# ViT tower on one core: a new order of ScalarE's first chunk copies and evacuations, and another stage order for image-row groups one and two

### What does this kernel compute?

```python
h = tok(x)                                  # x (128, 3, 224, 224) -> (128, 65, 128)
h = h + attn(layernorm(h))                  # gated attention with an EMA
h = h + ffn(layernorm(h))                   # 8 experts choose 1024 tokens each

def tok(X):      # 8 x 8 patches of 28 x 28 pixels, 3 planes
    patches = X.reshape(B, 3, 8, 28, 8, 28).transpose(0, 2, 4, 1, 3, 5).reshape(B, 64, 2352)
    tokens = einsum('bpi,hi->bph', patches, W) + b
    return concatenate([class_token, tokens], axis=1) * pos_embed

def attn(x):     # per patch position: the 128 images are the sequence
    value = relu(x @ Wv.T + bv)
    base = relu(ema(x) + x * omega) @ Wm.T + bm      # residual weight, qk, gate, intermediate
    attn = softmax((qk * w0 + b0) * s @ (qk * w1 + b1).T + rel_bias)
    h = relu(intermediate + (attn @ value * gate) @ Wh.T + bh)
    return layernorm(x + sigmoid(base0) * (h - x)) * ln_w + ln_b

def ffn(x):
    probs = softmax(x @ Wr, axis=0)
    vals, idx = top_k(probs.T, 1024)                 # per expert
    out_e = gelu(x[idx] @ W1 + b1) @ W2 + b2
    return zeros.at[idx].add(vals * out_e)
```

### Which lines change?

ScalarE copies chunk 0 before the weight evacuations, chunk 1 between the matrix weights and the token weights, and chunks 2 and 3 after them. Its `Exp` of the EMA constants moves behind the token weight evacuations, and so does the one evacuation that needs a late constant (`relb`), whose matmul TensorE now does last in the prologue under a count of its own. VectorE waits for the token weight alone before it rearranges it. For image rows 1 and 2, slots follow the list LATE: attention stages come earlier and all chunk copies, loads and shifts later in the slot, each chunk's copies together; and TensorE runs its token passes after stages V, L, D, I and Q only (FILL_LATE). Row 0 and rows 3 to 7 keep SLOT. Bodies that only moved in the file are left out below.

```diff
@@ -360,11 +360,17 @@
                 "w 2", "C 2 1", "L b", "C 2 2", "W 2", "C 3 0", "c a", "Y b", "C 3 3", "w 3", "C 3 1", "d a", "F a", "M b",
                 "D a", "I a", "C 3 2", "W 3", "v a", "Q b", "R b", "K 1"]
 
+        LATE = ["S b", "T a", "U b", "Z b", "P b", "N a", "K 0", "X a", "E a", "C 0 3", "w 0", "C 0 0", "C 0 1", "C 0 2",
+                "W 0", "O b", "A a", "H b", "C 1 3", "w 1", "C 1 0", "C 1 1", "C 1 2", "W 1", "V a", "J b", "L b", "c a",
+                "Y b", "C 2 3", "w 2", "C 2 0", "C 2 1", "C 2 2", "W 2", "d a", "F a", "M b", "D a", "I a", "v a",
+                "Q b", "R b", "C 3 3", "w 3", "C 3 0", "C 3 1", "C 3 2", "W 3", "K 1"]
+        LATE_ROWS = range(1, 3)
+
         def slot(i, u, a, b, tokens, more):
 
 
             keep = []
-            for entry in SLOT:
+            for entry in LATE if i in LATE_ROWS else SLOT:
                 s, *w = entry.split()
                 if s == "K":
                     if tokens and u == 1:
@@ -575,7 +581,7 @@
                 if k % 4 == 0 and begun(hy - 1):
                     pool.wait_ge(*pe_tok[k // 4].done(hy - 1))
                 if k == 4 and hy == 0:
-                    pool.wait_ge(*pe_pro.done(7))
+                    pool.wait_ge(*pe_pro.done(8))
                 for a in range(2):
                     pool.dma_start(area(slice(ROWS, KROWS), k // 4, a, m0, m0 + CCOL // 2),
                                  ST[EXTRA * a:EXTRA * a + EXTRA, n % 2, :, :, :]).then_inc(extras[n % 2].sem, 16)
@@ -662,131 +668,6 @@
             act.dma_start(lnb[:, :], bass.AP(ln_b.tensor, 0, [[0, 128], [1, D]])).then_inc(c_loaded.sem, 16)
 
 
-            act.wait_ge(*c_loaded.done(0))
-            act.activation(ema_t[:, 0:2, :], ema_in[:, 0:2, :], ACT.Exp, scale=-1.0).then_inc(pro_sig.sem, 1)
-
-            wt = WT[:, :, :].rearrange("p t k -> p (t k)")
-            evacs = [(VT[:, :], bank[5][:, 0:120]), (WvT[:, :], bank[5][:, 128:384]),
-                     (WmT[:, 0:4, :].rearrange("p k d -> p (k d)"), bank[6][:, :]),
-                     (WmT[:, 4, :], bank[7][:, 0:128]),
-                     (WhT[:, :, :].rearrange("p k d -> p (k d)"), bank[7][:, 128:384]),
-                     (relb[:, :], bank[7][:, 384:512])]
-            waits = [0, 0, 1, 2, 2, 2]
-            for (dst, src), w in zip(evacs, waits):
-                act.wait_ge(*pe_pro.done(w))
-                act.activation(dst, src, ACT.Copy).then_inc(pro_evac.sem, 1)
-            for n in range(4):
-                act.wait_ge(*pe_pro.done(3 + n))
-                act.activation(wt[0:KROWS, 512 * n:512 * n + 512], bank[n][0:KROWS, :], ACT.Copy)\
-                    .then_inc(pro_evac.sem, 1)
-            act.wait_ge(*pe_pro.done(7))
-            act.activation(wt[0:KROWS, 2048:2304], bank[4][0:KROWS, 0:256], ACT.Copy).then_inc(pro_evac.sem, 1)
-            act.activation(wt[0:ROWS, 2304:2432], bank[4][0:ROWS, 256:384], ACT.Copy).then_inc(pro_evac.sem, 1)
-            act.wait_ge(*consts_done.done(0))
-
...
@@ -804,9 +685,136 @@
                 if piece == C - 1:
                     ins.then_inc(copied.sem, 1)
 
-            for k in range(4):
+            def first_copy(k):
                 for piece in range(C):
                     stage_C(k, piece, 0)
+
+            def evacuate(n, dst, src):
+                act.wait_ge(*pe_pro.done(n))
+                act.activation(dst, src, ACT.Copy).then_inc(pro_evac.sem, 1)
+
+            wt = WT[:, :, :].rearrange("p t k -> p (t k)")
+            first_copy(0)
+            evacuate(0, VT[:, :], bank[5][:, 0:120])
+            evacuate(0, WvT[:, :], bank[5][:, 128:384])
+            evacuate(1, WmT[:, 0:4, :].rearrange("p k d -> p (k d)"), bank[6][:, :])
+            evacuate(2, WmT[:, 4, :], bank[7][:, 0:128])
+            evacuate(2, WhT[:, :, :].rearrange("p k d -> p (k d)"), bank[7][:, 128:384])
+            first_copy(1)
+            for n in range(4):
+                evacuate(3 + n, wt[0:KROWS, 512 * n:512 * n + 512], bank[n][0:KROWS, :])
+            evacuate(7, wt[0:KROWS, 2048:2304], bank[4][0:KROWS, 0:256])
+            evacuate(7, wt[0:ROWS, 2304:2432], bank[4][0:ROWS, 256:384])
+            act.wait_ge(*c_loaded.done(0))
+            act.activation(ema_t[:, 0:2, :], ema_in[:, 0:2, :], ACT.Exp, scale=-1.0).then_inc(pro_sig.sem, 1)
+            evacuate(8, relb[:, :], bank[7][:, 384:512])
+            first_copy(2)
+            first_copy(3)
+            act.wait_ge(*consts_done.done(0))
+
+            def copy(dst, src, done):
...
             run(act, {"C": stage_C, "T": stage_T, "X": stage_X, "E": stage_E, "F": stage_F, "D": stage_D, "I": stage_I,
                       "U": stage_U, "P": stage_P, "H": stage_H, "L": stage_L, "Q": stage_Q, "R": stage_R})
 
@@ -868,7 +876,6 @@
                 ins.then_inc(dve_pro.sem, 1)
                 dve.wait_ge(*dve_pro.done(steps[0] - 1))
 
-            dve.wait_ge(*c_loaded.done(0))
             dve.wait_ge(*w_loaded.done(0))
             wn = WN.rearrange("o (c p q) -> o q p c", c=C, q=PATCH)
             part = PATCH // 2
@@ -882,6 +889,7 @@
             last.then_inc(wp_ready.sem, 1)
 
 
+            dve.wait_ge(*c_loaded.done(0))
             dve.wait_ge(*pro_sig.done(0))
             chain(dve.tensor_scalar(ema_t[:, 0:2, :], ema_t[:, 0:2, :], 1.0, None, ALU.add))
             chain(dve.reciprocal(ema_t[:, 0:2, :], ema_t[:, 0:2, :]))
@@ -893,7 +901,7 @@
             chain(dve.tensor_tensor(ema_c[:, :], ema_t[:, 3, :], ema_in[:, 3, :], ALU.mult))
             chain(dve.tensor_scalar(ema_c[:, :], ema_c[:, :], EMA_SCALE, None, ALU.mult))
             chain(dve.tensor_scalar(nbv[:, :], nbv[:, :], -1.0, None, ALU.mult))
-            dve.wait_ge(*pro_evac.done(4))
+            dve.wait_ge(*pro_evac.done(0))
             chain(dve.tensor_scalar(derived[:, 0:1], vcol(R_QKW), QSCALE, None, ALU.mult))
             chain(dve.tensor_scalar(derived[:, 1:2], vcol(R_QKB), QSCALE, None, ALU.mult))
             chain(dve.tensor_tensor(derived[:, 2:3], vcol(R_BMX + 4), vcol(R_BH), ALU.add))
@@ -1324,9 +1332,7 @@
             last.then_inc(pe_pro.sem, 1)
             pe.transpose(bank[7][:, 0:128], WmN[:, 4, :], ident[:, :])
             for k in range(VC):
-                pe.transpose(bank[7][:, 128 + 128 * k:256 + 128 * k], WhN[:, 128 * k:128 * k + 128], ident[:, :])
-            pe.wait_ge(*c_loaded.done(0))
-            last = pe.matmul(bank[7][:, 384:512], flip, relN, start=True, stop=True)
+                last = pe.transpose(bank[7][:, 128 + 128 * k:256 + 128 * k], WhN[:, 128 * k:128 * k + 128], ident[:, :])
             last.then_inc(pe_pro.sem, 1)
             pe.wait_ge(*wp_ready.done(0))
             for n in range(4):
@@ -1336,6 +1342,9 @@
             for k in range(2):
                 pe.transpose(bank[4][0:KROWS, 128 * k:128 * k + 128], WP[:, 16 + k, 0:KROWS], ident[:, :])
             pe.transpose(bank[4][0:ROWS, 256:384], WP[:, 18, 0:ROWS], ident[:, :]).then_inc(pe_pro.sem, 1)
+            pe.wait_ge(*c_loaded.done(0))
+            pe.wait_ge(*pro_evac.done(4))
+            pe.matmul(bank[7][:, 384:512], flip, relN, start=True, stop=True).then_inc(pe_pro.sem, 1)
             pe.wait_ge(*pro_evac.done(11))
             pe.wait_ge(*consts_done.done(0))
 
@@ -1356,11 +1365,12 @@
 
 
             FILL = {"T": 4, "P": 1, "V": 3, "L": 5, "D": 1, "I": 4, "Q": 1}
+            FILL_LATE = {"V": 4, "L": 6, "D": 2, "I": 4, "Q": 3}
             FILL_CLS = {"T": 4, "X": 4, "V": 6, "D": 2, "I": 2}
             place = [0]
 
             def tokens_after(s, i, a, u):
-                n = PASSES if s == "end" else (FILL_CLS if a is CLS else FILL).get(s, 0)
+                n = PASSES if s == "end" else (FILL_CLS if a is CLS else FILL_LATE if i in LATE_ROWS else FILL).get(s, 0)
                 while n and place[0] < PASSES * (u + 1):
                     token_pass(place[0], i)
                     place[0] += 1
```

More of the change, by code:

```diff
@@ L662, in _, with stage_C @@
             act.dma_start(lnb[:, :], bass.AP(ln_b.tensor, 0, [[0, 128], [1, D]])).then_inc(c_loaded.sem, 16)
+            def stage_C(k, piece, hy):
+                if piece == C:
+                    return
+                n = CHUNKS * hy + k
+                if piece == 0:
+                    act.wait_ge(*load[n % RING].done(n // RING))
+                    if k % 4 == 0 and begun(hy - 1):
+                        act.wait_ge(*pe_tok[k // 4].done(hy - 1))
+                px = RAW[0:ROWS, n % RING, :].rearrange("p (m r q) -> p m r q", r=2, q=PATCH)
+                m0 = CCOL // 2 * (k % 4)
+                ins = act.activation(
+                    area(slice(0, ROWS), k // 4, piece, m0, m0 + CCOL // 2).rearrange("p m j r -> p m r j"),
+                    px[:, :, :, REST * piece:min(REST * piece + REST, PASSES)], ACT.Copy)
+                if piece == C - 1:
+                    ins.then_inc(copied.sem, 1)
@@ new lines, in first_copy @@
+            def first_copy(k):
+                for piece in range(C):
+                    stage_C(k, piece, 0)
```

(5 more changed lines are left out.)

### Where does the old version spend its time?

The page is one execution under the profiler, slowest core; times in us unless marked ns, Lnnn a source line. Parts: engine busy times, 40 slices in busy tenths (PEclk is TensorE's granted clock), DMA queues, the critical chain, the costliest instruction groups (busy, mean ns, idle before and its releaser), DMA issues.

```text
span 986.6 us, 9758 instructions
## 1 busy us (share of the span) xinstructions
PE 756.6 (77%) x2896; PEld 396.9 (40%) x2896; DVE 556.1 (56%) x1238; ACT 446.5 (45%) x730; POOL 477.7 (48%) x488
## 2 busy tenths in 40 slices
PE   0168489999999999999999995625128899788771
PEld 0123235544544554454445543414114455344330
DVE  0210157778778877877787777592687543231110
ACT  0634357656665775666566522321253132222220
POOL 2233444555545554645555322261110768888885
PEclk9778789999999999999999996856556799899896
DMA  9699998898889889888988111000010233343432
GB/s 224 155 207 212 199 208 203 195 217 192 207 196 218 195 206 218 198 191 200 217 191 197 49 31 34 21 12 11 22 14 1 47 53 63 63 66 63 66 38 27
DMA packets 135681, 126.39 MB, mean 128 GB/s; under 512 B 17605, under 2 KB 126013, under 8 KB 135501
## 3 DMA queue, kind: packets, MB, share of 16 engines
q1 hardware_dynamic: 113600, 91.27, 40.1%
q0 software_dynamic: 19488, 33.51, 18.0%
q10 hardware_dynamic: 2540, 0.99, 0.5%
HBM read 87.99 MB, written 12.98 MB: 102 GB/s over the span
## 4 chain that ended last, share of the span: by engine, by line
PE 25%; DVE 24%; POOL 20%; issue 15%; DMA 8%; ACT 5%; SPq 2%; ACTq 1%; DVEq 0%; POOLq 0%
PE bank L1352 10%; POOL out L620 9%; POOL XS L610 6%; DMA XS<-in_x 5%; DVE Y L966 4%; PE bank L1450 3%; DVE stats L916 3%; DVE O L908 3%; DVE XR L908 2%; DVE QT L1041 2%; ACT XS L819 2%; POOL rsB L492 2%; PE bank L1435 2%; PE bank L1481 2%; SPq L421 2%
## 5 line engine op out<-in xcount | busy, mean ns | idle before, releaser
L1352 PE MATMUL bank<-XS,WT 126*128 126x512 f32 (+1 forms) x608 | 313.2, 651 | 33.9 <-DMA XS<-XS 33.9
L801 ACT ACTIVATE XS<-XS 84x1152 f32<-84x1152 f32 (+1 forms) x192 | 187.6, 1027 | 34.7 <-DMA XS<-in_x 32.5
L1352 PEld LDWEIGHTS bank<-XS,WT 126*128 126x128 f32 (+1 forms) x608 | 113.2, 195 | 169.7 <-issue 168.8
L567 POOL COPY XS<-XS 84x1152 f32<-84x1152 f32 x64 | 89.0, 1390 | 82.1 <-DMA XS<-in_x 79.1
L620 POOL DMA_INDIRECT out<-XS x64 | 103.3, 1614 | 26.6 <-issue 18.6
L580 POOL DMA_DIRECT2D XS<-XS x128 | 71.3, 560 | 56.0 <-PE bank L1352 41.1
L610 POOL DMA_INDIRECT XS<-token_rows,XS x64 | 65.0, 1016 | 47.8 <-DVE XS L1244 28.6
L966 DVE TENSOR_TENSOR_SCAN Y<-qdec,XT 128x512 f32<-128x512 f32 (+1 forms) x68 | 78.5, 1175 | 8.4 <-ACT XT L688 8.4
L848 ACT ACTIVATE XS<-bank,VT 128x512 f32<-128x512 f32 x64 | 44.0, 687 | 66.8 <-PE bank L1562 66.8
L1562 PE MATMUL bank<-XS 128*128 128x512 f32 x128 | 69.5, 693 | 1.4 <-ACT XS L688 0.8
L972 DVE SCALAR_TENSOR_TENSOR ET<-Y,ema_c,ET 128x512 f32<-128x512 f32 (+1 forms) x68 | 61.7, 907 | 1.8
(11 more groups left out here) (236 smaller groups left out, 1289.3 us busy)
## 6 DMA issues: line engine op xcount, KB each, us to landing
XS<-in_x SPq DMA_DIRECT2D x192, 392.0 KB
XS<-XS POOLq DMA_DIRECT2D x128, 189.0 KB, 7.6
out<-O SPq DMA_DIRECT2D x16, 256.0 KB, 6.7
token_rows<-XR SPq DMA_DIRECT2D x16, 256.0 KB, 6.9
XS<-in_L_ffn_W SPq DMA_DIRECT2D x16, 256.0 KB, 3.1
XS<-in_L_tok_W SPq DMA_DIRECT2D x1, 1176.0 KB, 9.3
XS<-token_rows,XS POOLq DMA_INDIRECT x65, 2.6
out<-XS POOLq DMA_INDIRECT x64
```

The source lines that it names most:

```text
L567: pool.tensor_copy(ST[0:ROWS, n % 2, :, :, :].rearrange("p m j r -> p m r j"), px[:, :, :, PASSES:PATCH])\
L801: ins = act.activation(area(slice(0, ROWS), k // 4, piece, m0, m0 + CCOL // 2).rearrange("p m j r -> p m r j"), px[:, :, :, REST * piece:m ...
L1352: ins = pe.matmul(TOK[half][:, :], WT[rows, t, :], area(rows, half, t // REST)[:, :, t % REST, :], start=(t == 0), stop=(t == PASSES - 1))
```

### What were the times without the change?

| | before |
|---|---|
| median of 3 runs | 994.54 us (993.32 to 994.76) |
| the profiled execution's own time | 988.4 us, span 986.6 us |
| TensorE matmul busy | 756.6 us (77%) |
| VectorE busy | 556.1 us (56%) |
| ScalarE busy | 446.5 us (45%) |
| GpSimd busy | 477.7 us (48%) |
| mean granted TensorE clock | 0.879 |

### What was expected?

The prediction took chunk arrival as the bound up to about 150 us, then each slot's stages and passes, with TensorE hardly waiting. It summed 994.5 - 8.5 - 8 + 7 = 985 us, range 977 to 992 us.

### Did it help?

Run time went up by 1.2%.

The changed kernel takes 1005.3 us (median of 4 runs, 1003.38 to 1007.12) against 993.93 us before (median of 4 runs, 991.54 to 994.76). The ratio is 1.0117, with a 95% interval of 1.0100 to 1.0133: it is slower by 1.2%, or about 11 us. Its profiled execution took 1007.12 us, with a span of 1005.3 us.

A forecast was written before the change was run, and what follows sets the result against it.

The forecast's parts named there:

- The prologue was to save 8 to 9 us: Prologue: copying chunk 0 by about 20 us issues the fourth load earlier, removing about one loading gap, 8 to 9 us.
- The first slot of row 1 was to begin the next one 8 us earlier: Row 1's first slot: ScalarE's stages wait for one chunk less, so the next slot begins up to 8 us earlier.
- The late slots were to give back 6 to 8 us, at about 3 us in each of three: Rows 1 and 2: without filler passes during the softmax wait, three of four slots take about 3 us more each.
- The blocks of three copies: Late slots of rows 1 and 2: larger blocks of chunk copies, 2.77 us, counted as a cost in the slower case.
- The stall where row 3 wants its data at T: Start of row 3, where data is wanted at stage T again: a short stall, no size given.
- The strongest way to the other side: All four late slots lose the whole filler and larger copy blocks, some 6 us each: about 1002 us; slower 0.05.

### Why was the prediction wrong?

The main cause of the measured outcome: in the slots of rows 1 and 2 (the late slots), TensorE lost the token passes that it used to run while it waited for the softmax. These passes stood between stage T (TensorE transposes the tokens of the newer group) and stage P (it transposes the softmax of the older group). TensorE was idle there for 4.5 us in each of three slots and then ran at the lower clock, so that a slot of 33.9 us (34.1 in one case) became one of 39.5 to 40.6 us. With only this new fill on top of the new prologue the kernel took 1004.4 us; without the new list and fill, with the prologue alone, 987.0 us. With them in rows 1 to 4 instead of 1 and 2 it took 1033.5 us.

The place of the passes, before (start us, us; L1383 is T, L1352 the passes, L1442 is P):

```profile
220.11 0.60 PE L1383 MATMUL bank<-ident,tokT 128*128 128x128 f32 x4
220.55 4.01 PE L1352 MATMUL bank<-XS,WT 126*128 126x512 f32 x8
224.41 0.65 PE L1442 MATMUL bank<-ident,S 128*128 128x128 f32 x4
```

After (L1393 is T, L1452 is P), with the sum of that wait over three slots:

```profile
184.59 0.60 PE L1393 MATMUL bank<-ident,tokT 128*128 128x128 f32 x4
189.70 1.12 PE L1452 MATMUL bank<-ident,S 128*128 128x128 f32 x4 [4.51 <-DVE S L1024]
...
PE bank L1452 <- DVE S L1024: 13.5, 3, 4.5
```

The two kernels' windows over three slots show both parts of it. Before (columns: window, us, busy time of PE, PEld, DVE, ACT and POOL, granted clock, DMA share, GB/s):

```profile
152.10:186.00 33.90, 32.51 (x114) 16.46 (x113) 27.95 (x58) 22.27 (x36) 18.61 (x22) 1.00 0.91 208
186.00:220.10 34.10, 32.52 (x114) 16.48 (x113) 25.70 (x56) 22.30 (x36) 17.98 (x21) 1.00 0.87 205
220.10:254.00 33.90, 32.53 (x115) 16.50 (x114) 27.93 (x58) 22.29 (x36) 17.78 (x21) 1.00 0.88 202
```

After:

```profile
145.10:184.60 39.50, 34.09 (x115) 18.85 (x114) 28.00 (x58) 21.88 (x36) 18.17 (x20) 0.91 0.78 186
184.60:224.80 40.20, 34.75 (x114) 19.50 (x113) 25.92 (x56) 21.81 (x36) 18.05 (x20) 0.92 0.71 172
224.80:265.40 40.60, 34.71 (x115) 19.37 (x114) 27.19 (x58) 21.86 (x36) 20.30 (x23) 0.92 0.70 171
```

TensorE was busy for 32.5 of 33.9 us of a slot (96%): it bounded the slot, and only 1.4 us of idle time were left into which work could be moved. In the middle slot it is now idle for 40.2 - 34.75 = 5.45 us instead of 1.6, which is 3.9 us, and the same instructions take 34.75 us instead of 32.52, which is 2.2 us. Together that is the 6.1 us that this slot lost. Over the three slots it is 12.4 us of idle time and 6.0 us of slower instructions, 18.4 us in all. VectorE and ScalarE were busy for about as long as before, and no more. The DMA share falls with the longer slots, and TensorE had no wait for a transfer in them.

The time behind the wait in that middle slot, first in the changed kernel, then in the same kernel with four useless matmuls put right behind stage T (same columns):

```profile
189.50:199.00 9.50, 8.36 (x31) 6.50 (x32) 4.69 (x9) 4.60 (x6) 4.70 (x5) 0.64 0.67 159
...
189.40:199.00 9.60, 8.15 (x40) 5.74 (x41) 6.53 (x10) 7.11 (x9) 6.26 (x7) 1.00 0.69 162
```

Point by point:

- **The prologue was to save 8 to 9 us.** The mechanism was right, the size too large. At the first slot of row 1 the gain is 4.3 us in the traces (5.2 us with the prologue alone, and 4.4 us one slot on), and with the prologue alone the kernel is faster by 6.6 us (987.03 against 993.62). The estimate took one whole chunk spacing of 8 us for the gap. A closer measure was in the trace before: the DMA share from 30 to 37 us was 0.21, and it became 0.97, so 5.3 us of transfer time were to be had there, and 1.5 us more from 37 to 46 us (0.80, then 0.97). The fourth chunk did come 8.3 us earlier, but before the change the fifth chunk had followed the fourth by only 5.6 us (45.51 and 51.11 us): ScalarE copied the first three chunks in one run of 8.03 us, and the nine transfers of the next three chunks were all issued between 36.8 and 46 us. By the eighth chunk the lead was 4.7 us (69.50 against 74.21 us).
- **The first slot of row 1 was to begin the next one 8 us earlier.** It gained 2.7 us (47.33 to 44.65 us). Here the two halves of the change work against each other: with the new list and the old fill that slot took 40.54 us, with the old list and the new fill 50.98 us, and with both old ones 48.13 us, all three behind the new prologue. The list was worth nearly what was forecast, 48.13 - 40.54 = 7.6 us, and the fill took 4.1 us of it back.
- **The late slots were to give back 6 to 8 us, at about 3 us in each of three. This is the step that failed.** They gave back 5.6, 6.1 and 6.7 us, and 2.6 us in the first slot of row 3, 21.0 us together. The prediction had both facts in hand, four passes of 3.84 us leave the place of the wait, and a slot has hardly any idle time to take them, and still priced a slot at 3 us. On this bounding engine, 96% busy, the idle stretch was lost almost in full: of a wait of 4.5 us, 3.9 to 4.5 us came on top of the slot's idle time. In the trace before, P followed T by 4.3 us (220.11 to 224.41 us), with passes in nearly all of it, and those passes should have been the price, before any other cost. With nothing but the fill new, the idle stretch is 3.7 us. Its own terms also did not give its sum: three slots at 3 us are 9 us, with a stall still to be added, and it took 7.
- **What was left out is the clock.** From 189.5 to 199 us, behind an idle stretch of 4.5 us, the granted clock averaged 0.64. With four useless matmuls put into the idle place it was 1.00 there, sixteen matmul records took 1.95 us instead of 3.62, and the slot was 2.1 us shorter. So the engine ran for most of that stretch at the lower of its two levels, 1.2 instead of 2.4 GHz. The Trainium skill describes this under "TensorE: Matmul & The Clock Gate", section "HAM oscillation — how this bites in real kernels": a wait between bursts of matmuls makes the next burst start cold, at the lower clock, each time round the loop. The trace agrees: the same instructions took 1.6, 2.2 and 2.2 us longer in the three slots. What the engine waited for here was the softmax, and in the section's example it is a DMA transfer.
- **The blocks of three copies** did cost something, but little. In the changed kernel ScalarE is in the last block (2.79 us) when T's transposes end, and P comes 5.09 us behind T (224.81 to 229.90 us); with the old list and the new fill it is 4.29 us (188.76 to 193.05 us). That is 0.8 us a slot. In all, the new list made three late slots 1.4, 2.3 and 1.2 us longer than the new fill alone had (39.49, 40.22 and 40.57 against 38.13, 37.93 and 39.33 us), and the first slot of row 3 2.6 us longer; what makes up the rest beside the 0.8 us was not separated.
- **The stall where row 3 wants its data at T** was forecast as short, and was: 1.5 us of waiting for ScalarE's copy, in a slot that took 36.48 instead of 33.9 us.
- The traces add up: -4.3 (prologue) - 2.7 (first slot) + 21.0 (later slots) = +14.0 us at the second slot of row 3, and the medians differ by 11.4 us. The rest of 2.6 us is less than what executions of one kernel differ by (990.0 to 997.4 us for the kernel before); it was not traced further.
- The strongest way to the other side had been named: all four late slots lose the whole filler, at some 6 us each, with 1002 us. Its mechanism is what happened, at 1005.3 us, and it deserved far more than a chance of 0.05. That its figure came near is in part luck. Four slots at 6 us less 8.5 us give 1010 us; 1002 us comes out only if the 8 us forecast for the first slot is taken off too. In the traces three late slots lost some 6 us and the first slot of row 3 2.6 us, the first late slot gained 2.7 instead of losing, and the prologue brought 4.3 us instead of 8.5.

The new list alone is no way out either, as the kernel with the new list and the old fill shows (998.2 us): with copies and shifts late in the slot, the passes behind T have no data, and TensorE waits for the shifted part instead, four times and 12.6 us together. In the four slots behind the first, the list alone lost 20.2 us against the prologue alone, the fill alone 13.6 us and both together 21.1 us, so their costs do not add up: each half by itself costs most of what both cost. Only dropping both gives the slot of 33.9 us back. The new list pays only in the first slot of row 1, where chunks are late whatever the list. List and fill used in row 1 alone ended even with the kernel before (994.0 us, ratio 0.9995), at 7 us more than the prologue alone.

What stays open: whether the new list with the old fill in that first slot only would add its 7.6 us to the prologue's gain was not tried, and neither was what it would cost to go back to the old list behind it.

### What carries over to other kernels?

Before moving filler work away from a wait, read the busy share of the engine in that very stage: at 96%, as here, the wait was paid almost in full every time round (3.9 to 4.5 us), and TensorE paid again behind it at the lower clock (1.6 to 2.2 us). For a gap in a load pipeline, the DMA share in the window of the gap (5.3 to 6.8 us of transfer time here) was nearer to the gain (4.3 to 6.6 us) than the spacing of the loads (8.0 us). And test apart the parts of a change that does two things: here a prologue worth 0.8% (987.0 us) was hidden under a stage order that cost 1.9% (1005.3 against 987.0 us).

### What was not expected of the hardware?

Useless matmuls in an idle place made the kernel faster: 999.35 us against 1005.3 us, and in one slot 3.60 us of extra work shortened the slot by 2.1 us. The matmuls were put right behind stage T in rows 1 and 2, where TensorE otherwise idles 4.5 us for the softmax. The effect was not even: two other slots with the same extra work had a mean clock of 0.96 and gained 0.0 and 0.9 us. The waits that were left in them (1.1 us for the softmax and 1.4 us for the normalised rows) are the same as in the slot that kept its clock, so what decides it is not shown here. Whole executions of this kernel differed in the same way: four of the eight took 996.7 to 998.7 us at a mean clock of 0.884 or 0.885, the other four 1000.1 to 1003.9 us at 0.881 or 0.882.
